# Unrolled bodies of two graph walks put through VectorE's step pipeline in groups of five

## The chip, the cores and the metric

One core of a Trainium2 chip runs the whole kernel as one program. The metric is the device time of one execution in microseconds (us). A run counts from its first to its last moment; the span of the profile counts from the first to the last instruction.

## The reference, cut to what matters

Two graph attention layers ("gnn1", "gnn2") over 6250 nodes and 106250 edges with 4 heads of 64 columns, and then a mixture of experts whose router is a third graph attention layer ("ffn", 4 heads of 4 columns, 131072 random edges plus loops). Each layer computes, for every edge, a score, and for every target node a softmax over its incoming edges and a weighted sum of the source rows:

```python
feat = (h @ W).reshape(n_nodes, n_heads, d)
e = el[src] + er[dst]
e = jnp.where(e > 0, e, NEG_SLOPE * e)
ex = jnp.exp(e - emax[dst])
alpha = ex / denom[dst]
rst = segment_sum(alpha[:, :, None] * feat[src], dst)
```

The second layer takes the rows of the first. The third takes a normalised sum of the input and the second, and needs the ffn edges sorted by target.

## The kernel before, in words

Nodes are sorted by their number of edges and laid out as 50 tiles of 128. A **walk** goes through a layer in **steps**: a step takes, for one tile, four incoming edges of each of its 128 nodes (four rounds), and four steps make a **body**. GpSimd fetches the source rows by 16 indirect gathers a body (L574) into a ring of four places, one for each step of a body, and writes the finished tile's rows with one indirect scatter (L578). GpSimd may refill a place once VectorE has weighed the step in it (`walk_rows_free`), so the ring is one body deep.

VectorE does a step in four parts. **Score** (L1537 to L1553) is a chain of small operations that finds the step's scores and the running maximum; it begins with waits and, at every second step, with loads of tile numbers into registers (L1531, L1533). ScalarE turns scores into exponentials. **Weigh** (L1560) multiplies the gathered rows by them into `prod`. TensorE sums `prod` over the rounds with eight matmuls on the identity (L944). **Rescale** (L1569) multiplies the tile's total, and **add** (L1576) adds TensorE's sum to it. Beside these, once a body, VectorE finishes a tile that is complete (`slot`, one quarter at each step, L1471 to L1511): its rows go over ScalarE and TensorE to the next layer's table, and GpSimd scatters them.

`body(bodies_here, beside)` takes a list of bodies and runs their steps as one pipeline: while step t is weighed and rescaled, step t-1 is added and step t+1 is scored. At the list's two ends the pipeline fills and drains: the first step is scored alone, and the last one is added after a wait for TensorE with nothing else to do. The callback `beside(t)` puts another piece of work into step t.

- gnn1 begins with a loop of 8 turns over lists of 5 bodies each (`TURN = 5`), beside which the ffn edges are counted (one-hot pairs, L1143). Then, unrolled, come 3 bodies beside which nodes are placed by rank (`ORDER_BODIES`), then 10 beside which the ffn sort is begun (`SORT_EARLY`), and then a loop of single bodies.
- gnn2 begins with 42 unrolled bodies beside which the sort goes on (`SORT_BODIES`, a stage of the sort at three of the four steps), and then a loop of single bodies.
- ffn is a loop of single bodies, and TensorE's experts run beside it.

In this trace gnn1 has 58 bodies, gnn2 58 and ffn 55. SyncE loads the indices, tile numbers and finished tiles' inputs ahead of them.

Of the kernel before, what the change touches and what calls it, by code (L numbers as in the profile page):

```python
# [46 lines left out]
STEPS = 4  # L47
# [64 lines left out]
def build(nc, t, out):  # L112

    ctx = ExitStack()
    with ctx:
# [124 lines left out]
        TURN = 5  # L240
        hist_steps = [b * STEPS + s for b in range(TURN) for s in range(STEPS) if s or b == TURN - 1]
        HIST_TURNS = GROUPS["ffn"] // len(hist_steps)
        HIST_BODIES = HIST_TURNS * TURN
        assert HIST_TURNS * len(hist_steps) == GROUPS["ffn"] and len(hist_steps) % 2 == 0
        ORDER_BODIES = -(-(TILES // PLACE_TILES + 1) // STEPS)
        SORT_EARLY = 10
        SORT_BODIES = -(-(17 * 18 // 2 + 1) // (STEPS - 1)) - SORT_EARLY
# [853 lines left out]
        def _(dve):  # L1101
# [61 lines left out]
            def hist_group(g, k, i):  # L1163

                dve.wait_ge(S(f"list_hot_used{i}"), list_base(g, "hot_used") + k + 1)
                one_hots(g, i, k, one_lo, one_hi, S(f"list_hot_ready{i}"))

            def starts(g):

                dve.wait_ge(S("list_hist_done"), list_base(g, "hist_done") + 1)  # L1170
                line(V.tensor_copy(deg, hist_ps))
                dve.sem_inc(S("list_for_pe"), 1)
                line(V.tensor_scalar(class_b, deg, float(CLASSES - 1), None, ALU.min))
                line(V.tensor_tensor(of_class, iota_b[:, 0:CLASSES, 0].unsqueeze(1).to_broadcast([P, TILES, CLASSES]),
                                     class_b.unsqueeze(2).to_broadcast([P, TILES, CLASSES]), ALU.is_equal))
                dve.sem_inc(S("list_for_pe"), 1)
                dve.wait_ge(S("list_from_pe"), list_mark(g, "colsum"))
                line(V.tensor_copy(colsum_b[0:TILES, :], bank[6][0:TILES, 2 * P:2 * P + 1].to_broadcast([TILES, P])))
                dve.sem_inc(S("list_for_pe"), 1)
                dve.wait_ge(S("list_from_pe"), list_mark(g, "starts"))  # L1180
                line(V.tensor_copy(start_f, bank[6][:, 0:TILES]))
# [266 lines left out]
            ffn_sort = []  # L1448

            def walk(L):  # L1450
# [170 lines left out]
                if L == "gnn1":  # L1621

                    with dve.Fori(0, HIST_TURNS) as k:
                        mine.enter(k, TURN * per)

                        def one_hot(t):
                            if t in hist_steps:
                                group = hist_steps.index(t)
                                hist_group("ffn", k * (len(hist_steps) // 2) + group // 2, group % 2)
                        body([TURN * k + b for b in range(TURN)], one_hot)  # L1630
                        mine.leave(HIST_TURNS)
                    starts("ffn")
                    ranks("ffn")
                    order = placed("ffn")
                    next(order)
                    for k in range(ORDER_BODIES):
                        body([HIST_BODIES + k], lambda t: next(order, None))
                    ffn_sort.append(sort("ffn"))
                    for k in range(SORT_EARLY):
                        body([HIST_BODIES + ORDER_BODIES + k], lambda t: next(ffn_sort[0], None) if t % STEPS else None)  # L1640
                    at = HIST_BODIES + ORDER_BODIES + SORT_EARLY
                if L == "gnn2":

                    for k in range(SORT_BODIES):
                        body([k], lambda t: next(ffn_sort[0], None) if t % STEPS else None)
                    at = SORT_BODIES
                with dve.Fori(0, n - at if at else n) as k:
                    mine.enter(k, per)
# [160 lines left out]
            line(V.memset(top[:, :], NONE))  # L1809
            lists("ffn")  # L1810
            walk("gnn1")
            dve.sem_inc(S("gnn1_walked"), 1)
            line(V.memset(top[:, :], NONE))
            walk("gnn2")
            first_gather("projf", "ffn")
            steps("ffn")
            slots("ffn")
            projection("projf", "ffn", lambda k, i: norm("projf", "ffn", k, i), 2 * 9, 2)
            last_gather("projf")
            walk("ffn")  # L1820

            sf = sums_f[:, 0:TILES * width(4)].rearrange("p (t h d) -> p t h d", t=TILES, h=HEADS)
# [116 lines left out]
```

## Time and profile before

| | |
|---|---|
| runs shown | 4962.62, 4965.95 and 4972.30 us, median 4965.95 |
| profiled execution | 4958.09 us, its span 4956.3 us |
| busy share of the span | VectorE 63%, GpSimd 63%, TensorE 54%, ScalarE 16% |
| gnn1 walk | about 578 to 1926 us |
| gnn2 walk | about 1948 to 3321 us |
| ffn walk | about 3639 to 4740 us |

The busy shares are means over stages with different limits; the stages have to be read apart. A stretch named below runs from the first weighing of one body to the first weighing of another.

### The profile page before, as it was taken

How to read it: one execution, taken by the hardware profiler on the slowest of the kernel's cores; microseconds unless marked ns; L12 is line 12 of the kernel's file. 1: busy time of each engine (PE TensorE's matmuls, PEld its weight loads, DVE VectorE, ACT ScalarE, POOL GpSimd, SP SyncE). 2: the span in 40 equal slices, each digit the busy share in tenths (PEclk: the TensorE clock that was granted, in tenths of full speed). 3: DMA queues.
4: the chain of work that ended last, by engine and by line, in shares of the span. 5: the costliest groups of instructions: out<-in, count | busy, mean ns of one | idle time of the engine just before them, and what ended most of it. 6: DMA issues, size and time to landing. Idle time of an engine off the chain costs nothing.

```text
span 4956.3 us, 70796 instructions
## 1 busy us (share of the span) xinstructions
PE 2689.6 (54%) x11994; PEld 2012.8 (41%) x11996; DVE 3119.9 (63%) x10966; ACT 804.0 (16%) x2557; POOL 3129.9 (63%) x3221
## 2 busy tenths in 40 slices
PE   5500266666665554555555455541379999999200
PEld 4300144444444343333333333331267777777200
DVE  8899477777777775777777776663533333333354
ACT  2100011111111110000000000001234444444100
POOL 1170677777765775766666667765467777777722
PEclk9755577777777776666666767765589999999655
DMA  3030344444432434443343334442112222222134
GB/s 100 28 104 12 66 105 106 105 105 104 104 93 75 100 101 86 105 102 100 97 102 95 97 102 114 114 84 65 34 30 38 36 38 36 36 38 36 23 118 147
DMA packets 318474, 393.34 MB, mean 79 GB/s; under 512 B 182616, under 2 KB 229337, under 8 KB 318325
## 3 DMA queue, kind: packets, MB, share of 16 engines
q0 software_dynamic: 136768, 299.86, 26.3%
q1 hardware_dynamic: 153248, 52.46, 4.4%
q10 hardware_dynamic: 28308, 39.67, 2.2%
q14 instruction: 133, 1.08, 0.1%
q8 instruction: 17, 0.28, 0.0%
HBM read 326.35 MB, written 65.51 MB: 79 GB/s over the span
## 4 chain that ended last, share of the span: by engine, by line
DVE 31%; issue 28%; POOL 17%; DVEq 9%; PE 8%; DMA 6%; POOLq 0%; SPq 0%; ACT 0%; ACTq 0%
POOL ring L574 15%; PE bank L944 6%; DVEq L1531 5%; DVE prod L1560 4%; DMA result<-prod,gi 2%; POOL region L574 2%; DVE region L1271 2%; DVE escore L1549 1%; DVE big L1576 1%; DVE tmax L1546 1%; DMA ring<-x,gi_in 1%; DVE zbuf L1540 1%; DVE tmax L1543 1%; DVE zbuf L1537 1%; DVE region L1264 1%
## 5 line engine op out<-in xcount | busy, mean ns | idle before, releaser
L574 POOL DMA_INDIRECT ring<-table,idx x2736 | 2640.6, 965 | 1041.3 <-issue 792.9
L944 PE MATMUL bank<-prod,ident 128*128 128x260 f32 x3712 | 1394.3, 541 | 1233.9 <-DVE prod L1560 1233.2
L944 PEld LDWEIGHTS bank<-prod,ident 128*128 128x128 f32 x3712 | 950.3, 268 | 1614.5 <-issue 1396.9
L1537 DVE TENSOR_TENSOR zbuf<-ring,er 128x16 f32<-128x16 f32 x684 | 122.0, 178 | 1171.1 <-DMA ring<-table,idx 689.0
L1560 DVE TENSOR_TENSOR prod<-ring,bank 128x1040 f32<-128x1040 f32 x464 | 571.4, 1231 | 1.1 <-issue 0.2
L1081 PE MATMUL bank<-region 128*128 128x256 f32 x1600 | 436.4, 420 | 73.9 <-ACT region L819 73.8
L703 ACT ACTIVATE bank<-escore 128x20 f32<-128x20 f32 x464 | 88.5, 191 | 2018.5 <-DVE escore L1550 2015.1
L1081 PEld LDWEIGHTS bank<-region 128*128 128x128 f32 x1600 | 313.8, 206 | 169.3 <-ACT region L819 93.4
L1072 PE MATMUL bank<-big,region 128*128 (+1 forms) x3200 | 379.5, 281 | 5.0 <-DVE row_f L1708 5.0
L1072 PEld LDWEIGHTS bank<-big,region 128*128 128x128 f32 x3200 | 370.0, 196 | 22.7 <-issue 22.7
L1576 DVE TENSOR_TENSOR big<-big,bank 128x260 f32 x464 | 194.4, 419 | 79.5 <-PE bank L944 78.2
L1143 DVE TENSOR_TENSOR region<-iota_b,region 128x1024 bf16<-128x1024 bf16 x464 | 221.1, 528 | 34.3 <-PE bank L880 25.9
L1569 DVE TENSOR_TENSOR big<-big,bank 128x260 f32 x464 | 197.2, 425 | 30.9 <-issue 3.2
L819 ACT ACTIVATE region<-bank,b1cols 128x128 f32<-128x128 f32 x800 | 212.7, 412 | 10.0 <-PE bank L1072 5.5
L578 POOL DMA_INDIRECT gnn_order<-region x50 | 57.7, 1153 | 215.4 <-DVEq L1218 200.5
L703 ACT ACT_TABLE_LOAD x108 | 138.6, 1283 | 301.0 <-issue 299.2
L578 POOL DMA_INDIRECT result<-prod,gi x50 | 52.3, 1046 | 168.0 <-DVE prod L1893 160.3
L703 ACT ACTIVATE eprob<-escore 128x20 f32<-128x20 f32 x220 | 48.2, 219 | 638.4 <-DVE escore L1550 635.5
L1270 DVE TENSOR_TENSOR region<-region 128x512 f32<-128x512 f32 x210 | 146.0, 695 | 4.2
L1082 PE MATMUL bank<-b2rows,ones_row 1*128 1x256 f32 x400 | 147.8, 450 | 0.0
L1271 DVE TENSOR_TENSOR region<-region 128x512 f32<-128x512 f32 x210 | 143.7, 684 | 0.0
L922 PE MATMUL bank<-ident,region 128*50 128x128 f32 x2 | 0.8, 408 | 262.6 <-DVEq L1324 262.6
(335 smaller groups left out, 3473.8 us busy)
## 6 DMA issues: line engine op xcount, KB each, us to landing
ring<-table,idx POOLq DMA_INDIRECT x2736
expert_outputs<-region ACTq DMA_DIRECT2D x100, 256.0 KB, 2.3
region<-expert_outputs SPq DMA_DIRECT2D x50, 512.0 KB, 4.1
idx<-gnn_slots SPq DMA_DIRECT2D x472, 2.0 KB
vecs<-x_ranked SPq DMA_DIRECT2D x59, 128.0 KB
table<-row ACTq DMA_DIRECT2D x50, 132.0 KB
big<-in_x SPq DMA_DIRECT2D x5, 1280.0 KB, 11.1
region<-in_L_ffn_W SPq DMA_DIRECT2D x2, 2048.0 KB, 12.0
```

What stands on the lines that cost most here:

```text
L574: pool.indirect_dma_start(tile, None, tab, bass.IndirectOffsetOnAxis(ap=index.bitcast(U32), axis=0)).then_inc(sem, 16)
L703: act.activation(to[s][:, :, :], escore[s][:, :, :], ACT.Exp).then_inc(S(f"walk_probs{s}"), 1)
L819: a = act.activation(hT[e][:, f, :], bank[e][:, f * P:(f + 1) * P], ACT.Gelu, bias=b1cols[:, e * FCH + f:e * FCH + f + 1])
L944: m = pe.matmul(bank[s % 2][:, 0:w], ident[:, :], prod[s % 2][:, r, :], start=(r == 0), stop=(r == ROUNDS - 1))
L1072: m = pe.matmul(bank[e][:, f * P:(f + 1) * P], w1_sb[:, e, h, f * P:(f + 1) * P], big2[:, bass.ds(k * DIM + h * P, P)], start=(h == 0), st ...
L1081: pe.matmul(y, hT[e][:, f, :], w2_sb[:, e, f, :], start=(f == 0), stop=False)
L1143: V.tensor_tensor(to, iota_b[:, 0:n, :].unsqueeze(1).to_broadcast(shape), value[:, c].rearrange("p (j u) -> p j u", u=NEAR).unsqueeze(2).t ...
L1271: line.put(V.tensor_tensor(b[:, :, 1, :], a[:, :, 0, :], a[:, :, 1, :], ALU.max))
L1531: tiles[t + q] = dve.value_load(tid[s // 2][0:1, 4 * q:4 * q + 1], min_val=0, max_val=TILES)
L1560: V.tensor_tensor(pr, rg[s][:, :, 0:w].rearrange("p r (h d) -> p r h d", h=HEADS), probs[s][:, 0:ROUNDS, :].unsqueeze(3).to_broadcast([P, ...
L1569: return mine.put(V.tensor_tensor(tot, tot, probs[t % STEPS][:, ROUNDS, :].unsqueeze(2).to_broadcast([P, HEADS, d + 1]), ALU.mult))
L1576: V.tensor_tensor(total(t), total(t), part, ALU.add).then_inc(S("walk_added"), 1)
```

## The change

In the three unrolled places `body` is called with lists of five bodies, where it was called with one body at a time. The three placement bodies become one list of three, the ten early sort bodies two lists of five, the 42 sort bodies of gnn2 eight lists of five and one of two. The pieces of sort and placement stay at the same steps. The three loops are as they were.

```diff
-                    for k in range(ORDER_BODIES):
-                        body([HIST_BODIES + k], lambda t: next(order, None))
+                    body([HIST_BODIES + k for k in range(ORDER_BODIES)], lambda t: next(order, None))
                     ffn_sort.append(sort("ffn"))
-                    for k in range(SORT_EARLY):
-                        body([HIST_BODIES + ORDER_BODIES + k], lambda t: next(ffn_sort[0], None) if t % STEPS else None)
+                    for k in range(0, SORT_EARLY, TURN):
+                        body([HIST_BODIES + ORDER_BODIES + k + b for b in range(TURN)], lambda t: next(ffn_sort[0], None) if t % STEPS else None)
                     at = HIST_BODIES + ORDER_BODIES + SORT_EARLY
                 if L == "gnn2":
 
-                    for k in range(SORT_BODIES):
-                        body([k], lambda t: next(ffn_sort[0], None) if t % STEPS else None)
+                    for k in range(0, SORT_BODIES, TURN):
+                        body(list(range(k, min(k + TURN, SORT_BODIES))), lambda t: next(ffn_sort[0], None) if t % STEPS else None)
                     at = SORT_BODIES
```

## Rows read from the trace of the kernel before

**Rows 1.** Page, chain that ended last: shares of the span by engine.

```profile
DVE 31%; issue 28%; POOL 17%; DVEq 9%; PE 8%; DMA 6%; POOLq 0%; SPq 0%; ACT 0%; ACTq 0%
```

**Rows 2.** Busy time by stretch; the columns stand in the first line.

```profile
core 0: us, PE busy (x) PEld busy (x) DVE busy (x) ACT busy (x) POOL busy (x), PEclk, DMA share, GB/s
...
1380.44:1401.48 21.04, 13.34 (x64) 10.46 (x63) 16.37 (x57) 3.36 (x10) 15.86 (x18) 0.82 0.39 104
1499.33:1817.12 317.79, 184.35 (x594) 132.56 (x594) 248.37 (x804) 43.68 (x130) 215.71 (x221) 0.76 0.38 94
1948.00:2975.20 1027.20, 532.56 (x1344) 358.50 (x1344) 768.21 (x2330) 49.50 (x210) 703.72 (x719) 0.68 0.40 100
2310.99:2333.63 22.64, 12.06 (x32) 8.08 (x32) 17.42 (x55) 1.18 (x5) 15.74 (x17) 0.73 0.37 96
2975.20:3298.70 323.50, 179.88 (x480) 126.27 (x480) 209.00 (x722) 17.69 (x75) 244.01 (x256) 0.70 0.45 112
3700.00:4600.00 900.00, 836.09 (x4692) 667.35 (x4691) 327.74 (x1988) 395.55 (x1172) 680.43 (x721) 0.94 0.23 37
```

**Rows 3.** Waits of GpSimd, 1948 to 2975 us: total us, times, longest.

```profile
POOL ring L574 <- DVE prod L1560: 121.5, 61, 9.5
```

**Rows 4.** Waits of VectorE, 1948 to 2975 us.

```profile
DVE big L1576 <- PE bank L944: 36.8, 28, 1.9
```

**Rows 5.** Timeline of VectorE over one gnn2 body boundary: start, duration, operation.

```profile
2321.27 1.23 DVE L1560 TENSOR_TENSOR prod<-ring,bank 128x1040 f32<-128x1040 f32 x1
...
2323.96 0.68 DVE L1270 TENSOR_TENSOR region<-region 128x512 f32<-128x512 f32 x1
...
2325.16 0.14 DVE L1481 COPY gi<-home 128x1 int32 x1
...
2325.69 1.23 DVE L1560 TENSOR_TENSOR prod<-ring,bank 128x1040 f32<-128x1040 f32 x1
...
2332.21 0.17 DVE L1537 TENSOR_TENSOR zbuf<-ring,er 128x16 f32<-128x16 f32 x1 [2.69 <-issue]
...
2333.63 1.24 DVE L1560 TENSOR_TENSOR prod<-ring,bank 128x1040 f32<-128x1040 f32 x1
```

**Rows 6.** Timeline of VectorE over a boundary inside a list, gnn1's first loop.

```profile
1376.08 0.18 DVE L1537 TENSOR_TENSOR zbuf<-ring,er 128x16 f32<-128x16 f32 x1 [2.36 <-issue]
1376.17 1.23 DVE L1560 TENSOR_TENSOR prod<-ring,bank 128x1040 f32<-128x1040 f32 x1
...
1379.05 0.97 DVE L1143 TENSOR_TENSOR region<-iota_b,region 128x1024 bf16<-128x1024 bf16 x2
1379.93 0.16 DVE L1511 COPY er<-vecs 128x4 f32 x1
1380.35 0.17 DVE L1537 TENSOR_TENSOR zbuf<-ring,er 128x16 f32<-128x16 f32 x1 [0.26 <-DVE er L1511]
1380.44 1.23 DVE L1560 TENSOR_TENSOR prod<-ring,bank 128x1040 f32<-128x1040 f32 x1
```

**Rows 7.** Chain that ended last, 2300 to 2334 us: start, duration, piece.

```profile
2302.52 3.57 PE bank L944 x8
...
2327.05 2.03 PE bank L944 x8
```

**Rows 8.** Timeline of VectorE at the boundary one body earlier.

```profile
2306.12 0.43 DVE L1576 TENSOR_TENSOR big<-big,bank 128x260 f32 x1 [1.61 <-PE bank L944]
2309.57 0.17 DVE L1537 TENSOR_TENSOR zbuf<-ring,er 128x16 f32<-128x16 f32 x1 [3.03 <-issue]
```

**Rows 9.** Waits of VectorE, gnn1's first loop (39 bodies, 578 to 1443.8 us).

```profile
DVE big L1576 <- PE bank L944: 3.3, 7, 0.5
...
DVE gi L1505 <- DMA table<-row,gi: 1.4, 3, 0.6
```

**Rows 10.** Waits of GpSimd in the same stretch.

```profile
POOL ring L574 <- DVE prod L1560: 25.2, 44, 2.0
```

**Rows 11.** GpSimd's gathers, gnn2's sort bodies: count | busy, mean ns | idle before.

```profile
L574 POOL DMA_INDIRECT ring<-table,idx x678 | 665.2, 981 | 311.3 <-issue 188.2 <-DVE prod L1560 121.5 <-DMA idx<-gnn_slots 1.5
```

**Rows 12.** GpSimd's gathers, ffn walk, 3700 to 4600 us.

```profile
L574 POOL DMA_INDIRECT ring<-table,idx x721 | 680.5, 944 | 219.8 <-issue 215.5 <-DMA idx<-ffn_slots 3.7 <-DVE prod L1560 0.6
```

**Rows 13.** Waits of VectorE, gnn2's loop of single bodies (15 bodies).

```profile
DVE big L1576 <- PE bank L944: 25.8, 29, 1.3
```

## The prediction

> **What bounds the kernel now.** I read the chain of waits on the page first: VectorE and "issue" carry 59% of it and GpSimd 17% [rows 1], so both engines set the end somewhere, and the stages had to be read apart by stretches [rows 2]. The change touches two: 13 bodies of gnn1 (317.79 us, 24.4 each) and 42 of gnn2 (1027.20 us, 24.46 each).
>
> In gnn2's stretch VectorE is busy for 768.21 of 1027.20 us and GpSimd for 703.72. The waits tell who holds whom: GpSimd stood still for 121.5 us for a place that VectorE had yet to weigh [rows 3]. So VectorE's sequence sets the pace, and GpSimd has 1027.2 - 121.5 = 905.7 us of work, 21.6 us a body. That is the floor: no change on VectorE alone brings a body below it for long. The loop of single bodies without sort runs at 323.50 / 15 = 21.57 us, near the same floor [rows 2].
>
> VectorE's idle time is 259 us, 6.2 a body. The timeline of a boundary shows where it sits. From the weighing of a body's last step at 2325.69 to that of the next body's first at 2333.63 there pass 7.94 us [rows 5], against 4.42 us between the two weighings before: the last step waits for its sum, then registers are loaded (2.69 us idle), and then the score chain runs alone (1.42 us).
>
> The same boundary inside a list of five can be read in gnn1's first loop, where the work beside is a one-hot pair in place of a sort stage [rows 6]. There the loads (2.36 us idle) come before the last weighing, and the next weighing follows 4.27 us later. A body there takes 21.04 us [rows 2].
>
> **The change part by part.**
>
> *Boundaries removed.* 55 calls become 12 (1 + 2 + 9), so 43 boundaries go: 2 + 8 in gnn1, 33 in gnn2.
>
> *A gnn2 boundary with TensorE quick.* Before: 4.42 us from the third weighing to the last, 7.94 on to the next body's first, 12.36 together [rows 5]. After: the loads and the first score operation move ahead of the last weighing, 4.42 + 2.36 + 0.09 = 6.87 us (the last two from 1376.08 and its 2.36 [rows 6]). From that weighing to the next, 4.27 us less the one-hot pair (1379.05 to 1379.93, 0.88) and gnn1's copy with its wait (to 1380.35, 0.42), plus a sort stage (2323.96 to 2325.16, 1.20), makes 4.17. Together 11.04, so 1.32 us are saved. If the loads keep gnn2's own 2.69, 0.99 are left. I take 1.2, nearer to the pipelined row, because that is the form that the code will have: 33 x 1.2 = 40 us.
>
> *The wait for TensorE.* The eight matmuls of a step took 2.03 us at one boundary and 3.57 at another [rows 7]; with 3.57 VectorE waited 1.61 us before its last add [rows 8]. Over the stretch this is 36.8 us [rows 4]. In a list, the add comes a whole step later, behind the next weighing: 4.17 + 1.15 us after the last weighing began, when TensorE, starting 1.24 after it, is done at 1.24 + 3.57 = 4.8. So the wait is covered by 0.5 us, by the score of the next step, the sort stage and the weighing. gnn1's first loop shows it: 3.3 us of such waits in 39 bodies, one for nearly each drain that the loop keeps [rows 9]. Of 36.8 us, 33/42 go: 29 us. If the cover failed, they would stay.
>
> *gnn1.* Ten boundaries, with the same loads and chain; the copy of `er` stands in both forms. I price them with the lower half of gnn2's bounds, 1.1 each: 11 us (10 to 13 by those bounds).
>
> *Moved.* `slot` quarter 3, the last sort stage and the loads now stand ahead of the last add. Behind the loads' wait for tile numbers stand the last weighing and all of VectorE; SyncE fetched those numbers in gnn1's first loop early enough for the 2.36 us row. No DMA is added or dropped, and the ring's refill order and SyncE's and GpSimd's queues are the same. Sort and placement work, 768 us of busy time with the rest, is unchanged: nothing.
>
> *What is late next.* 33 x 1.2 + 29 = 69 us off 1027 leave 958 us, against GpSimd's 905.7. In a list of five normal bodies VectorE needs about 5 x 21.3 plus one drain (1.2 + 0.9), 108.7 us, and GpSimd 107.8: almost level. GpSimd falls behind by a few tenths a body and catches up at the drain, as in gnn1's first loop, where it idled only 25.2 us in 39 bodies [rows 10] and VectorE went at 21.04.
>
> The Trainium skill has a rule that would take part of this gain. "VectorE: DVE Perf Modes", section "The DRAIN you can't avoid", says that a VectorE operation does not start until the one before has emptied the pipe, and that leaving out semaphores does not change that. The trace differs: the score's first operation lasts 0.18 us and the weighing behind it begins after 0.09 [rows 6]. By the rule the overlap would be nothing, and 43 x 2 x 0.09 = 8 us of the sum would fall away; the sum goes by the row.
>
> *Sum.* 40 + 29 + 11 = 80 us. The profiled execution's span becomes 4956.3 - 80 = 4876 and its own time 4958.1 - 80 = 4878. The median of the runs stands 7.9 us above that execution, so I forecast 4965.95 - 80 = 4886 us.
>
> **The rivals.**
>
> *GpSimd becomes the bound.* Its gathers took 944 ns where VectorE was busy for 36% of the time and 981 where it was for 75% [rows 2, 11, 12]. VectorE's share rises to 768/958 = 80%. With 17 issues of 0.981 + 0.30 idle, a body costs 21.8 us; if no slack from the drains were banked, each list of five would take 108.9 plus a drain of 2.1, 111 us against 108.7. Over eleven lists that is 25 us back: 4911. Against it: gnn1's first loop at the same load. It decides once 17 issues take over 21.4 us and the ring's one body is used up.
>
> The Trainium skill gives this a mechanism: "GPSIMD Engine Reference", section "1. Specifications", says that GpSimd's SBUF interfaces are shared with VectorE and that operations with two SBUF inputs contend. The two gather rows agree in sign, by 4%.
>
> *The wait for TensorE moves.* In gnn2's loop, whose steps are shorter, adds waited 25.8 us in 15 bodies, 29 times, so on inner steps too [rows 13]. If sort steps behave like that, the 29 us stay: 4915. Against it: a sort stage adds 1.2 us of cover.
>
> *Slower.* In a list, a finished tile's quarter 2 of one body needs `row` free, which waits for the scatter of the body before; GpSimd issues that only behind four gathers of the following body. At present this cost 1.4 us in 39 bodies [rows 9]. If GpSimd ran more than about 4 us late (four gathers and a scatter, 6.4 us, and a landing, inside the 14.2 us from a first weighing, 2310.99 [rows 2], to that quarter, 2325.16 [rows 5]), VectorE would stop there each body. The gain is 1.9 us a boundary, so a stop of 2.6 us in each of 43 bodies ends at 4965.95 - 80 + 112 = 4998. GpSimd's near-level load is what speaks for it; the first loop against.
>
> *No effect.* If the drains only covered GpSimd's time, nothing would change. The 121.5 us that GpSimd waited speak against it.
>
> **How the numbers follow.** Forecast 0.76, GpSimd as bound 0.09, the wait moved 0.07, slower 0.04, no effect 0.04. Less than 0.2% (10 us) can't be told from no change here. The forecast's own bounds: 0.99 to 1.32 a boundary (-7, +5 us), runs of 4963 to 4972 (-3, +6), and TensorE's 29 us, which may be off by a third with the clock that it is granted (0.68 in this stretch [rows 2], a mean of its two levels). I let the range reach to both lesser gains: 4864 to 4916. Faster 0.92, same 0.04, slower 0.04.
>
> **What would show it.** In the changed profile gnn2's first 42 bodies should take about 958 us and gnn1's 13 about 307; VectorE's waits for TensorE in them about 8 us; GpSimd's waits for `prod` about 50 us in place of 121.5; a boundary inside a list about 6.9 and 4.2 us. The loops should not move. Waits on a gather or on the scatter's landing in these stretches would be the rivals. I would be wrong if boundaries in lists kept a TensorE wait, or if GpSimd's issues became dearer.

## The result, and the profile after

| kernel | median, us | runs, us | ratio to the kernel before, 95% interval |
|---|---|---|---|
| before | 4964.73 | 4962.62 to 4972.30 | |
| changed | 4877.01 | 4871.48 to 4878.28 | 0.9818 [0.9801, 0.9835] |

The change takes 87.7 us off; the forecast was 4886 us, with a range of 4864 to 4916. The profiled execution took 4878.28 us, its span 4876.5 us against 4956.3 before.

The chain that ended last, by engine, answers to [rows 1]: TensorE's share fell from 8% to 7%, GpSimd's from 17% to 16%, and VectorE with "issue" still carries most.

```profile
DVE 30%; issue 30%; POOL 16%; DVEq 9%; DMA 7%; PE 7%; SPq 1%; POOLq 0%; ACT 0%; ACTq 0%
```

The stretches tell more. The windows of the changed kernel follow, over the stretches of [rows 2] that the change touches: gnn1's 13 unrolled bodies, gnn2's 42 sort bodies, one gnn2 body with TensorE quick, and gnn2's loop. The columns are those of [rows 2].

```profile
1502.24:1808.39 306.15, 189.87 (x594) 136.28 (x594) 241.99 (x804) 43.71 (x130) 214.32 (x221) 0.76 0.39 98
1940.67:2887.96 947.29, 526.55 (x1344) 356.13 (x1344) 751.62 (x2330) 49.53 (x210) 708.69 (x717) 0.71 0.44 109
2341.29:2362.26 20.97, 11.48 (x33) 7.76 (x33) 16.82 (x55) 1.18 (x5) 16.09 (x17) 0.74 0.42 114
2887.96:3210.28 322.32, 171.74 (x480) 119.87 (x480) 208.39 (x721) 17.69 (x75) 244.31 (x257) 0.74 0.47 113
```

gnn2's bodies went from 1027.20 to 947.29 us, gnn1's from 317.79 to 306.15, and the loop, whose code is the same, stayed. The two stretches give 91.5 us; the span fell by 79.8. The other 11.7 us came back in places that the change leaves alone: 2.9 ahead of gnn1's unrolled bodies, 0.2 in gnn1's loop, gnn2's loop and the way between them, 3.4 between gnn2 and ffn, 5.1 behind the first weighing of ffn's last body. That last piece takes between 237.8 and 249.2 us over the fourteen kernels profiled here, all with the same code there, so its 5.1 us are within the spread of single executions.

The waits of the changed kernel over gnn2's 42 bodies (total us, times, longest), VectorE's and then GpSimd's, answer to [rows 3, 4]:

```profile
DVE zbuf L1537 <- issue: 139.9, 83, 3.0
DVE zbuf L1537 <- DMA ring<-table,idx: 6.3, 2, 3.9
DVE big L1576 <- PE bank L944: 4.2, 5, 1.3
...
POOL ring L574 <- DVE prod L1560: 25.5, 26, 5.1
```

VectorE's waits for TensorE fell from 36.8 us to 4.2, and GpSimd's for VectorE from 121.5 to 25.5. No wait for the scatter's landing has appeared. GpSimd's gathers in the same bodies answer to [rows 11]; one takes 987 ns:

```profile
L574 POOL DMA_INDIRECT ring<-table,idx x676 | 667.3, 987 | 226.4 <-issue 198.8 <-DVE prod L1560 25.5 <-DMA idx<-gnn_slots 2.1
```

The first row of VectorE's waits is the loads of tile numbers (and what else the score's first operation waits for without a releaser); before it was this, in the same view of the kernel before:

```profile
DVE zbuf L1537 <- issue: 159.8, 82, 3.0
```

VectorE's timeline of the changed kernel over a boundary inside a list (start, duration, operation, idle before) answers to [rows 5]:

```profile
2351.76 1.23 DVE L1560 TENSOR_TENSOR prod<-ring,bank 128x1040 f32<-128x1040 f32 x1
...
2355.05 0.69 DVE L1271 TENSOR_TENSOR region<-region 128x512 f32<-128x512 f32 x1
2355.65 0.15 DVE L1481 COPY gi<-home 128x1 int32 x1
2355.84 0.42 DVE L1483 TENSOR_TENSOR row<-vecs 128x256 f32<-128x256 f32 x1
2358.18 0.17 DVE L1537 TENSOR_TENSOR zbuf<-ring,er 128x16 f32<-128x16 f32 x1 [1.93 <-issue]
2358.28 1.23 DVE L1560 TENSOR_TENSOR prod<-ring,bank 128x1040 f32<-128x1040 f32 x1
...
2362.26 1.23 DVE L1560 TENSOR_TENSOR prod<-ring,bank 128x1040 f32<-128x1040 f32 x1
...
2363.51 0.43 DVE L1576 TENSOR_TENSOR big<-big,bank 128x260 f32 x1
```

From the third weighing to the last there pass 6.52 us and from that to the next body's first 3.98, 10.50 together where it was 12.36. The last step's add now stands at 2363.51, behind the next weighing, and lengthens that step: first to second weighing takes 5.91 us (the median of the 33 bodies with such a boundary), 5.63 before.

The weighings give a ledger of all 33 boundaries that left gnn2. Its last interval, from a body's last weighing to the next body's first, is the one in which the pipeline was drained before. The ledger adds the distances between starts of L1560 over the 33 bodies that end in such a boundary, in every kernel the same bodies. Two experiments that are told below stand in it too.

| us, 33 bodies of gnn2 | before | changed | add ahead | score behind |
|---|---|---|---|---|
| first to second weighing | 188.0 | 195.3 | 187.5 | 195.5 |
| second to third | 170.6 | 170.5 | 170.2 | 169.9 |
| third to last | 156.3 | 227.0 | 226.1 | 156.9 |
| last to the next first | 303.1 | 145.9 | 203.8 | 207.1 |
| sum | 818.0 | 738.7 | 787.6 | 729.4 |

The change takes 157.2 us out of the drained interval and pays 70.7 and 7.3 us of it back in the two others: 79.3 us net.

### The profile page after: what moved, and what is told of

Read it like the earlier page. It is cut to its first block, busy times and chain, and to the rows that moved or that the text cites. A ratio compares the mean times of both kernels' runs of the same rounds, so it can differ in the third digit from the quotient of the medians.

```text
span 4876.5 us, 70743 instructions
## 1 busy us (share of the span) xinstructions
PE 2685.1 (55%) x11994; PEld 2010.4 (41%) x11996; DVE 3095.7 (63%) x10966; ACT 805.2 (17%) x2557; POOL 3135.2 (64%) x3221
## 4 chain that ended last, share of the span: by engine, by line
DVE 30%; issue 30%; POOL 16%; DVEq 9%; DMA 7%; PE 7%; SPq 1%; POOLq 0%; ACT 0%; ACTq 0%
POOL ring L574 14%; DVEq L1531 5%; PE bank L944 4%; DVE prod L1560 3%; DMA result<-prod,gi 3%; DVE region L1271 2%; POOL region L574 2%; DMA ring<-table,idx 2%; DMA ring<-x,gi_in 1%; DVE escore L1549 1%; DVE tmax L1546 1%; DVE zbuf L1540 1%; DVE tmax L1543 1%; DVE region L1265 1%; DVE region L1264 1%
## 5 line engine op out<-in xcount | busy, mean ns | idle before, releaser
L1560 DVE TENSOR_TENSOR prod<-ring,bank 128x1040 f32<-128x1040 f32 x464 | 571.2, 1231 | 1.0 <-issue 0.4
```

Source lines behind the costliest of these rows:

```text
L1560: V.tensor_tensor(pr, rg[s][:, :, 0:w].rearrange("p r (h d) -> p r h d", h=HEADS), probs[s][:, 0:ROUNDS, :].unsqueeze(3).to_broadcast([P, ...
```

## The experiments

Each kernel was timed in five rounds beside the kernel before, whose medians there lay between 4961.1 and 4965.7 us. "Changed" is the kernel of the diff. The stretches are those of one profiled execution each; gnn2's 42 bodies took 946.2, 947.3 and 950.6 us in the three kernels that have the same code there, which tells how far one of them can be trusted.

| run | median, us | ratio to before, 95% interval | gnn1's 13 bodies, us | gnn2's 42, us |
|---|---|---|---|---|
| lists in gnn1 alone | 4954.68 | 0.9974 [0.9963, 0.9984] | 305.7 | 1028.5 |
| lists in gnn2 alone | 4893.46 | 0.9851 [0.9838, 0.9865] | 323.0 | 946.2 |
| lists of two | 4905.19 | 0.9880 [0.9865, 0.9895] | 310.4 | 969.0 |
| one list in each walk | 4861.62 | 0.9790 [0.9776, 0.9803] | 303.3 | 935.1 |
| add ahead | 4927.35 | 0.9926 [0.9913, 0.9940] | 315.6 | 993.4 |
| score behind | 4869.43 | 0.9810 [0.9796, 0.9823] | 312.2 | 936.3 |
| a gather more, changed | 4917.24 | 0.9909 [0.9894, 0.9924] | 305.0 | 988.2 |
| a gather more, before | 4962.28 | 1.0003 [0.9993, 1.0012] | 318.5 | 1021.5 |
| lists without sort work | 4874.38 | 0.9817 [0.9804, 0.9831] | 305.7 | 950.6 |
| loads ahead | 4847.30 | 0.9763 [0.9749, 0.9776] | 291.8 | 931.8 |
| one list, score behind | 4849.75 | 0.9770 [0.9757, 0.9783] | 305.0 | 925.4 |
| the same, loads ahead in gnn1 | 4836.48 | 0.9745 [0.9732, 0.9758] | 290.6 | 924.4 |

**Each walk by itself.** gnn2's call is put back to single bodies in the first run, gnn1's two calls in the second.

```diff
-                    for k in range(0, SORT_BODIES, TURN):
-                        body(list(range(k, min(k + TURN, SORT_BODIES))), ...)
+                    for k in range(SORT_BODIES):
+                        body([k], ...)
```

> Only gnn1's 13 unrolled bodies are in lists (3, 5, 5); gnn2's 42 stay single. Theory (each removed boundary pays by itself): 10 boundaries go, gnn1's stretch takes about 306 us as in the changed kernel, gnn2's about 1027 as before; time about 4965 - 12 = 4953 us. Rival (the gain hangs on both walks together, through GpSimd or through the state that gnn1 leaves to gnn2): gnn2's stretch moves too, and the time is not near 4953.

> Only gnn2's 42 sort bodies are in lists; gnn1's 13 stay single. Theory: 33 boundaries go at 80/33 = 2.4 us each as the changed kernel's trace shows, time about 4965 - 79 = 4886 us; with the 69 us of the forecast 4896. Rival as for the run with gnn1's lists alone: the two gains don't add up to 88 us.

The savings are 11 and 72 us, and together 83 of the 88 us of the whole change, so the two places are independent. The stretches move where the lists are; where they aren't they keep their time, but for gnn1's 323.0 us in the second run, 5 us above the kernel before; the cause of that is open.

**How long a list.** The 42 bodies go through in pairs, and then in one list (gnn1's 13 too). That removes 21 and 41 boundaries in gnn2 in place of 33.

```diff
-                    for k in range(0, SORT_BODIES, TURN):
+                    for k in range(0, SORT_BODIES, 2):
```

> All unrolled bodies in lists of two (gnn1: 2, 1 and five of 2; gnn2: twenty-one of 2): 27 of 55 boundaries go (6 in gnn1, 21 in gnn2) in place of 43. Theory (a fixed price for each): 6 x 1.2 + 21 x 2.4 = 58 us, time about 4907 us. Rival (GpSimd's pace is already the bound in lists of five, so most of the gain comes with the first boundaries removed): time within 10 us of the changed kernel's 4877.

> gnn1's 13 unrolled bodies in one list and gnn2's 42 in one list: 10 more boundaries go (2 in gnn1, 8 in gnn2). Theory (fixed price, GpSimd not yet the bound): 2 x 1.2 + 8 x 2.4 = 22 us below the changed kernel, 4855 us, with GpSimd's waits for a weighed place falling to about 20 us in gnn2's stretch. Rival (GpSimd is the bound inside lists): less than 8 us, 4869 to 4877, since the drains gave GpSimd the time to catch up.

Lists of two came within 2 us of the theory's 4907; one list gave 15.4 of its 22 us, more than the rival's 8. By gnn2's stretch the first 21 boundaries give 58.2 us (2.77 each), the next 12 give 21.7 (1.81 each), the last 8 give 12.2 (1.52 each). (These are numbers of boundaries; the lists of five keep four that the lists of two remove.) So the later ones are worth less. VectorE's waits in gnn2's 42 bodies show most of the reason, in lists of two

```profile
DVE big L1576 <- PE bank L944: 8.7, 6, 1.9
```

and in one list:

```profile
DVE gi L1481 <- DMA x<-row,gi: 3.1, 4, 1.2
DVE big L1576 <- PE bank L944: 1.7, 2, 1.3
```

The wait for TensorE goes 36.8, 8.7, 4.2, 1.7 us at 0, 21, 33 and 41 boundaries, so the first half of them took nearly all of it; why the drains that stayed in lists of two found TensorE quicker is not shown. Without it the three groups are worth 1.43, 1.43 and 1.21 us a boundary; the last is 1.8 us short in all, inside the spread of single executions, and against it stand 3.1 us of new waits for the scatter's landing. GpSimd's waits for VectorE go 121.5, 54.8, 25.5, 17.6 us, so its room shrinks as well, but up to 33 boundaries these rows show nothing that it took back.

**The order of the add.** At the inner boundaries the last step's add is done ahead of the next body's first weighing, with a wait for its end, as a drained pipeline does it. The loads stay where the change puts them.

```diff
+                        added = early and t and t % STEPS == 0
+                        if added:
+                            mine.need(scaled)
+                            sem, value = add(t - 1)
+                            hold(dve, sem, value)
...
-                        if t and on_pe:
+                        if t and on_pe and not added:
```

> The changed kernel, but at the 43 inner boundaries of its lists the add of a body's last step is done ahead of the next body's first weighing, after a wait for TensorE, as a drained pipeline does it; the loads stay where the changed kernel has them, ahead of the last weighing. Theory (of the sum's two terms in gnn2, the cover of the wait for TensorE is one of its own, 29 us foretold): VectorE's waits for TensorE in gnn2's 42 bodies go from 4.2 us back towards the 36.8 of the kernel before, and the hold at each boundary costs some 0.25 us more of order (43 x 0.25 = 11 us): 4877 + 13 to 29 + 11, so 4895 to 4915 us, with 4900 the likeliest. Rival (the gain is all of the loads' place and the overlap of the score; TensorE's wait would be absorbed elsewhere, by GpSimd's lag): within 5 us of the changed kernel, 4877 to 4882 us.

It lost more than either theory allowed: some 50 us of the 88. VectorE's waits of this run over gnn2's 42 bodies:

```profile
DVE zbuf L1537 <- issue: 138.6, 83, 3.3
DVE big L1576 <- PE bank L944: 29.5, 30, 1.3
DVE zbuf L1537 <- DVE big L1576: 16.1, 33, 0.8
```

The wait for TensorE is back with 25.3 us more than in the changed kernel. Beside it stands the wait for the add's end, in which VectorE is empty. The theory had 0.25 us a boundary for it; it took 16.1 us over 33 boundaries, 0.49 each. In the ledger the drained interval grows by 57.9 us, and the first step gives 7.8 back. The granted clock of the stretch was 0.65, against 0.71 in the changed kernel, with TensorE busy for 558.55 us in place of 526.55; so a part of the 25.3 us may be a slower TensorE. How much is open.

**The place of the loads and the score.** This is the other half: the add stays behind the next weighing, but the loads and the whole score of the next body's first step stand behind the last sort stage, alone, as in a drained pipeline.

```diff
+                        for _ in kept:
+                            pass
+                        if late and (t + 1) % STEPS == 0:
+                            kept, nxt = nxt, iter(())
                         next(nxt, None)
                         weigh(t)
```

> The other half of the run with the add ahead: at the 43 inner boundaries the add of the last step stays behind the next body's first weighing, as in the changed kernel, but the loads and the whole score of that next step stand behind the last step's rescale, sort stage and finishing quarter, alone, as a drained pipeline has them. Theory (the two halves are about additive; in gnn2's 33 inner boundaries the order of the add was worth 49 us between the changed kernel and the run with the add ahead, the place of the loads and of the score 30): gnn2's 42 bodies take 967 to 980 us, gnn1's 13 about 307 to 310, VectorE's waits for TensorE in gnn2 stay under 8 us, and the time is 4895 to 4910 us. Rival (the two halves overlap: loads that run while TensorE sums cost nothing, so that either half alone gives most of the gain): gnn2 955 us or less, 4885 us or less. Second rival (the add's order is worth something only once the loads are out of the way): gnn2 990 us or more, 4920 us or more.

The first rival's numbers hold, and by more than it said: gnn2 takes 936.27 us, 11.0 less than in the changed kernel. Its words "either half alone" don't: in the ledger this half gives 88.6 us, more than the whole change with 79.3, and the other one, the add-ahead run, 30.4. So in gnn2 moving the loads and the score ahead of the last weighing is no gain once the add has moved; it costs 9.3 us over the 33 boundaries of the ledger. The waits say where it went; in gnn2's 42 bodies of this run they are

```profile
DVE zbuf L1537 <- issue: 109.4, 82, 3.0
...
DVE big L1576 <- PE bank L944: 1.7, 2, 1.3
```

The idle time at the loads is 50.4 us less than before the change, though the loads stand in the same place. The chain of waits shows the loads themselves, as VectorE's queue (DVEq). In the kernel before, the timeline's last add and the chain's first and last load of [rows 5]'s boundary:

```profile
2329.10 0.42 DVE L1576 TENSOR_TENSOR big<-big,bank 128x260 f32 x1
```

```profile
2330.08 0.31 DVEq L1531
...
2331.67 0.18 DVEq L1533
```

With the score behind, the timeline's last sort operation and the score's first, and the chain's loads:

```profile
2359.10 0.69 DVE L1271 TENSOR_TENSOR region<-region 128x512 f32<-128x512 f32 x1
2361.15 0.17 DVE L1537 TENSOR_TENSOR zbuf<-ring,er 128x16 f32<-128x16 f32 x1 [1.36 <-issue]
```

```profile
2359.03 0.31 DVEq L1531
2359.33 0.22 DVE region L1271
...
2360.61 0.18 DVEq L1533
```

And in the changed kernel, at the boundary shown above, the chain's loads:

```profile
2356.05 0.31 DVEq L1531
...
2357.65 0.18 DVEq L1533
```

The three loads take the same time in all three, 1.77, 1.76 and 1.78 us from the start of the first to the end of the last. What differs is what VectorE does meanwhile. Before, they begin 0.56 us after the last add has ended (2329.52), because the code waits for that add; VectorE is empty for all of them, 2.69 us in all. With the score behind they begin 0.07 us ahead of the last sort operation, which runs beside them, and 1.36 us of idle time are left. In the changed kernel they begin 0.21 us before the `row` operation ends, and 1.93 us are left. Over the 33 boundaries VectorE's idle time around these loads, up to the score's first operation, is 89.3 us before, 65.1 in the changed kernel and 34.8 with the score behind, with medians of 2.67, 1.92 and 1.00 us; so the last of the three boundaries shown is one of its slower ones.

The net gain of 9.3 us is thus made of two parts: the loads' idle time falls by 30.3 us, and the score, which now runs alone, costs some 21, 0.64 a boundary (an estimate, by difference).

The Trainium skill describes this: "Perfetto Trace Analysis", section "Sequencer Loop", has an engine's sequencer push engine instructions into a queue and start control instructions itself. The trace agrees: the first load starts at 2359.03, while the sort operation that stands ahead of it in the code starts at 2359.10.

In gnn1 the same edit costs 6.1 us (312.2 against 306.2). There the copy of `er` stands ahead of the loads, the code waits for its end, and they find VectorE empty again, as they nearly do in the changed kernel (medians of 2.28 and 2.19 us over gnn1's unrolled bodies). So the loads win nothing there, and the 0.61 us at each of ten boundaries fit the cost of a score that runs alone. One row of that run's timeline:

```profile
1629.94 0.17 DVE L1537 TENSOR_TENSOR zbuf<-ring,er 128x16 f32<-128x16 f32 x1 [2.29 <-issue]
```

**Loads behind a long operation.** If the loads cost only what no queued work covers, they should be nearly free right behind the issue of a weighing. In this run, over the changed kernel, the unrolled lists load two steps ahead.

```diff
                         weigh(t)
+                        if ahead and t + 2 < steps:
+                            load(t + 2)
```

> The changed kernel, but in its unrolled lists the tile numbers of a step are loaded into registers two steps ahead, right behind the issue of a weighing (1.23 us long), in place of right ahead of the score that uses them. Theory (the loads run beside what is queued ahead of them on VectorE, 2.1 us for three of them, so they show as idle time only for what is longer than the queued work): the idle of 2.08 us at a body's last step and of 1.64 at its first fall to about 0.8 and 0.2, VectorE gains some 2.5 us a body, gnn2 comes down to GpSimd's own work, 906 to 925 us in place of 947, and gnn1's 13 bodies to 280 to 296 in place of 306: 4830 to 4855 us. Rival (a load costs its idle time wherever it stands, or the score's small operations now wait in its place): 4873 to 4881 us.

The time fell by 30 us, inside the theory's range; gnn2 ended 7 us above it. VectorE's waits over gnn2's 42 bodies (the edit moves the line numbers by 5: L1542 is the score's first operation, L1545 its second, which now follows the loads, L1581 the add):

```profile
DVE zbuf L1545 <- issue: 33.1, 43, 1.2
DVE zbuf L1542 <- DMA ring<-table,idx: 30.3, 29, 4.0
DVE gi L1481 <- DMA x<-row,gi: 27.1, 16, 2.9
DVE zbuf L1542 <- issue: 25.0, 9, 3.0
DVE big L1581 <- PE bank L944: 16.1, 9, 2.9
```

The idle time at the loads went from 139.9 us to 33.1 + 25.0 = 58.1. Of these 81.8 us, 24.0 came back as waits for gathers, 27.1 as waits for the scatter's landing and 11.9 as waits for TensorE: 63.0, which leaves 18.8, and the stretch fell by 15.4. In gnn2 the next limit is GpSimd; in gnn1, where it waited for VectorE for 49.8 us in the changed kernel (27.6 of them at once), 14.4 us were won.

**GpSimd's room.** One gather more a body, into a tile that nobody reads, in gnn2's 42 sort bodies, on the changed kernel and on the one before.

```diff
+                        if extra is not None and s == 0:
...
+                            gather(extra_row[:, :], table[L], idx[0][:, 0:1], S("ranked_x_in1"))
```

> The changed kernel with one more gather a body on GpSimd in gnn2's 42 sort bodies, into a tile that nobody reads. It takes GpSimd about 1.28 us (0.98 and 0.30 between issues), 42 x 1.28 = 54 us. Theory (after the change GpSimd is within 1 us a body of being the bound: 947.3 us, of which it waits 25.5 for VectorE, so 921.8 of work): its work becomes 975.5 us, and gnn2's stretch is 976 to 985 us in place of 947, so +29 to +38 us: 4906 to 4915 us. Rival (VectorE is still well short of GpSimd's pace, and GpSimd has slack that the waits don't show): gnn2 947 to 955 us, 4877 to 4885 us.

> The kernel before with the same extra gather, 42 x 1.28 = 54 us of GpSimd's time. Theory (before the change GpSimd had 121.5 us of waiting in this stretch, 2.9 us a body, which is more than the 1.28 of the gather): the waits fall to some 65 to 75 us and the stretch grows by no more than 10 us, mostly where a body has little slack: 4965 to 4975 us. Rival (GpSimd set the pace of many bodies already, and its waits are only where it was ahead): +25 us or more, 4990 us or more.

The windows of gnn2's 42 bodies, first on the changed kernel:

```profile
1938.32:2926.50 988.18, 531.09 (x1344) 359.26 (x1344) 752.95 (x2329) 49.51 (x210) 744.80 (x758) 0.70 0.44 110
```

on the kernel before,

```profile
1955.66:2977.14 1021.48, 534.77 (x1344) 359.31 (x1344) 767.71 (x2330) 49.52 (x210) 739.76 (x758) 0.68 0.42 106
```

and GpSimd's waits for VectorE there:

```profile
POOL extra_row L575 <- DVE prod L1570: 45.8, 21, 8.4
...
POOL ring L575 <- DVE prod L1570: 10.5, 27, 1.9
```

The same 42 gathers were free before the change (the time's ratio is 1.0003), since they went into GpSimd's waits, 56.3 us in place of 121.5, and cost 40.9 us of the stretch after it. That is more than the 29 to 38 foretold, and the waits of VectorE on the changed kernel with the extra gather name the reason (line numbers are 10 higher here; L1491 is the copy of the tile's rows' places at quarter 2):

```profile
DVE gi L1491 <- DMA x<-row,gi: 31.5, 23, 3.5
```

This is the stop that the prediction's slower rival described: GpSimd, late, issues the scatter too late for the next tile. With 6.5 us more of waits for TensorE (10.7 in place of 4.2) and 2.3 for gathers (8.6 in place of 6.3) it makes up 40.3 of the 40.9 us. In the changed kernel itself this row does not stand.

**Lists where no work stands beside.** Ten more bodies of gnn2, behind the sort, are unrolled in two lists of five.

```diff
+                    for k in range(SORT_BODIES, SORT_BODIES + 10, TURN):
+                        body([k + b for b in range(TURN)])
+                    at = SORT_BODIES + 10
```

> The changed kernel, and ten further bodies of gnn2, those behind the sort, taken out of the loop of single bodies, unrolled and put through in two lists of five; no work stands beside them, and VectorE is busy there for 209.0 of 323.5 us in 15 bodies. Eight more boundaries go. Theory (GpSimd's 16 gathers and a scatter, 21.5 us a body, set the pace there already, so a removed drain gives nothing): those ten bodies keep 21.4 to 21.6 us each and the time is 4873 to 4879 us. Rival (a removed boundary gives its 1.6 us and its waits for TensorE wherever it is): 8 x 2.4 = 19 us less, 4858 us.

The ten bodies took 212.91 us, against 215.26 in the changed kernel's loop: 0.3 us for each of eight boundaries, and the time is 2.6 us less, inside the spread of runs. The same ten bodies took 213.8 to 216.5 us in the other twelve kernels, so the saving is hardly clear of their spread, and far from the rival's 19 us. VectorE's waits in the ten bodies of this run:

```profile
DVE zbuf L1537 <- issue: 34.7, 25, 2.9
DVE gi L1481 <- DMA x<-row,gi: 15.5, 8, 2.3
DVE big L1576 <- PE bank L944: 10.1, 12, 2.9
DVE zbuf L1537 <- DMA ring<-table,idx: 5.8, 6, 1.8
```

In the changed kernel these were 44.5, 1.8, 15.7 and nothing. Where GpSimd sets the pace, most of a drain that goes comes back as another wait.

**What the runs point to.** gnn2's 42 bodies in one list with the score behind, and then gnn1's list of 13 with its loads two steps ahead.

> All 42 bodies of gnn2 in one list and all 13 of gnn1 in one, as in the run with one list (4861.6 us), and in gnn2 the loads and the score of a body's first step stand behind the last step's sort stage (5.76 us from the last weighing in the run with the score behind, with 4.42 before it, against 4.00 and 6.51 with the score ahead: 0.33 us less a boundary). Theory (the two savings add until GpSimd's own work is reached, 905.7 us before and 917.5 in the run with one list): 41 x 0.33 = 13 us, of which GpSimd may keep half: gnn2 922 to 930 us in place of 935, the time 4849 to 4857 us. Rival (GpSimd sets the pace of gnn2 in the run with one list already): gnn2 933 us or more, 4859 us or more.

> The run with one list and the score behind (4849.8 us), and in gnn1's list of 13 bodies the tile numbers are loaded two steps ahead, behind the issue of a weighing, as in the run with the loads ahead. There gnn1's 13 bodies took 291.8 us, here 305.0; gnn2 stays at 925. Theory (the two stages don't touch each other): 13 us less, 4834 to 4840 us. Rival (with one list in gnn1 nothing lets GpSimd catch up, so that the loads' idle time turns into waits for its gathers and for the scatter's landing): gnn1 300 us or more, 4845 us or more.

Both theories held. The last is the best kernel of the study, 4836.48 us (4834.28 to 4839.45), 40.5 us below the changed kernel. Its windows over gnn1's and gnn2's unrolled bodies:

```profile
1502.10:1792.67 290.57, 184.63 (x594) 132.84 (x594) 242.84 (x804) 43.70 (x130) 214.52 (x219) 0.76 0.41 102
1925.73:2850.11 924.38, 535.29 (x1344) 359.28 (x1344) 760.50 (x2330) 49.51 (x210) 698.39 (x716) 0.69 0.44 111
```

GpSimd waits there for VectorE for 19.2 us in gnn2, which leaves 905 us, 21.6 a body, as [rows 2, 3] gave for the floor. The same subtraction gives up to 921.8 us in the kernels between, as the next section tells, so this match proves no floor.

## Why the prediction was right, and where its reasons were not

**The bound.** VectorE's order set gnn2's pace and GpSimd stood close behind: right. A gather more was free before and cost 0.97 us a body after. The floor of 905.7 us was read too low: by the same subtraction GpSimd's own time in the changed kernel is 947.3 - 25.5 = 921.8 us. Of the 16.1 us between them 5.0 are busy time (708.69 against 703.72), and 10.6 are idle time ahead of gathers that nothing releases (198.8 us in 643 gaps against 188.2 in 612). Such a gap of 0.31 us between two issues lies inside the wait where GpSimd waits, and the subtraction takes it out as well. With a gap for each of the 719 operations the work before is an estimated 703.7 + 719 x 0.31 = 927 us, and 931 in the changed kernel, whose 947.3 us had less than 2% to go. So 25.5 us of waiting were left where about 50 were foretold.

The gathers took 987 ns in place of 981, but that is no sign of VectorE's higher share. Over the fourteen kernels they take 968 to 988 ns in these bodies, with VectorE busy for 75 to 82% of the time and in no order (988 at 75% with lists in gnn1 alone, 975 at 82% in the last kernel of the study). In gnn2's loop, with VectorE busy for 64 to 65%, the mean is 949 to 955 ns; the median is 946 to 949 in both places, so a few long gathers make the difference, and what lengthens them is not shown. The contention that the Trainium skill gives in "GPSIMD Engine Reference", section "1. Specifications", is therefore neither shown nor excluded here. The prediction's 944 ns against 981 sets ffn's short rows against gnn2's long ones.

**The wait for TensorE, 29 us.** It measured 36.8 - 4.2 = 32.6, and the cover was the one named, the next weighing and what stands ahead of it. The add-ahead run brought 25.3 back. That it goes boundary by boundary, 33 of 42, was too simple: lists of two, with half of the drains left, had lost 28.1 of the 36.8 already.

**A quick boundary, 1.2 us (0.99 to 1.32), 40 us in 33.** This is the term that was mis-sized, and its reason was wrong. The ledger has 79.3 - 32.6 = 46.7 us for it, 1.42 each, above its upper bound. At the quick boundary shown, the saving was 12.36 - 10.50 - 0.28 = 1.58. Three numbers were off, partly against each other: the loads' idle is 1.93 us here, not 2.36, the way from the last weighing to the next 3.98, not 4.17, and the add, moved behind the next weighing, costs that step 0.28, which the step "From that weighing to the next" left out. Of the 46.7 us the loads' idle time is 24.2 (89.3 against 65.1).

The reason was that the loads and the first score operation "move ahead of the last weighing". Undone by itself, that move is worth less than nothing in gnn2: 729.4 us without it, 738.7 with it. The overlap of the score does save time; the loads' new place, behind a short operation, loses more. What paid is the order of the add: with it the code no longer waits, with nothing queued behind, for TensorE and then for the add's end. That second wait held back the loads as well, so that they ran beside an empty engine. From the add-ahead run to the changed kernel the order gives 48.9 us, and from the kernel before to the score-behind run 88.6. The two halves overlap, since each covers the loads with something: the move alone (before to add ahead) gives 30.4, and after the other it takes 9.3 away.

**gnn1, 11 us.** It measured 11.6.

**The overlap of two operations.** In the changed kernel the score's first operation starts at 2358.18, lasts 0.17 us, and the weighing starts at 2358.28, 0.10 after it, as in [rows 6]. The prediction read "VectorE: DVE Perf Modes", section "The DRAIN you can't avoid", in the Trainium skill only in part: behind the rule that the next operation waits for an empty pipe, the same paragraph says that "A next op that is not held starts earlier". So the trace does not contradict the paragraph as a whole, and the prediction's 8 us rest on half of it.

**The rivals.** GpSimd did not become the bound of the changed kernel, but it stands close: one gather more a body cost 40.9 us there. TensorE's wait did not move to inner steps. The scatter's landing cost nothing here; the mechanism is real and came with that gather, some 1.28 us more of GpSimd's work a body. That the drains only covered GpSimd's time is true of the bodies without sort work, and not of these.

**The sum.** 80 us were foretold off the span and 79.8 came, and that closeness is luck: the terms measured 32.6 + 46.7 + 11.6 = 90.9 us, the two stretches gave 91.5, and 11.7 came back where the code is unchanged. The medians, 87.7 us apart, rest on more executions, and they lie nearer to the measured terms than to the 80.

## What to carry to other kernels

A pipeline drain is priced by what it makes wait for an empty engine, not by the wait at its end alone: look in the chain of waits for when register loads start against when the queued work ends. Put them behind the issue of a long operation, ahead of any wait for a result. Before counting on a series of such savings, read from the waits what is left to save and how much room the next engine has: here the first half of the boundaries took most of TensorE's wait, and where no work stood beside, a boundary gave next to nothing. When an engine's own work is read as the stretch less its waits, add the gaps between issues that lie inside the waits.

## What the runs showed of the hardware

Three loads of registers on VectorE took 1.76 to 1.78 us at the three boundaries shown. As idle time they cost 2.69 us behind a wait for the last result (median of 33 boundaries 2.67), 1.93 behind a short operation of 0.42 us (1.92) and 1.36 behind a sort stage with two operations of 0.69 us (1.00). With the loads right behind the issue of a weighing, the idle time of gnn2's 42 bodies fell from 139.9 us to 58.1.
